# Window attention on one core: the opening's weight DMAs, context rounding and first products in another order

**Profiler page.** The page is one execution under the profiler, slowest core; times in us unless marked ns, Lnnn a source line. Parts: engine busy times, 40 slices in busy tenths (PEclk is TensorE's granted clock), DMA queues, the critical chain, the costliest instruction groups (busy, mean ns, idle before and its releaser), DMA issues.

```text
span 128.5 us, 2815 instructions
## 1 busy us (share of the span) xinstructions
PE 121.1 (94%) x926; PEld 114.7 (89%) x926; DVE 103.5 (81%) x192; ACT 97.6 (76%) x240; POOL 86.9 (68%) x62
## 2 busy tenths in 40 slices
PE   6999999799999999999999999999999999997970
PEld 6799889699997989998999899989999999996860
DVE  3893699958996997979797979796979798899660
ACT  4464898858997979988998889887988889672400
POOL 5008390836669494989598959895989894949800
PEclk9999999769999999999999999999999999999997
DMA  3994224760865598645883487448991202020243
GB/s 58 269 379 136 87 82 115 204 257 0 296 142 138 132 233 293 179 149 144 264 190 144 129 270 190 151 133 263 199 348 52 82 0 82 5 82 0 82 162 101
DMA packets 11237, 19.98 MB, mean 155 GB/s; under 512 B 1728, under 2 KB 3008, under 8 KB 11216
## 3 DMA queue, kind: packets, MB, share of 16 engines
q1 hardware_dynamic: 10896, 19.31, 48.8%
q10 hardware_dynamic: 320, 0.43, 1.3%
HBM read 10.03 MB, written 4.19 MB: 111 GB/s over the span
## 4 chain that ended last, share of the span: by engine, by line
PE 82%; DVE 6%; ACT 3%; DMA 3%; issue 2%; SPq 0%; DVEq 0%; ACTq 0%
PE q_ps L1341 18%; PE o_ps L1341 16%; PE a_ps L1418 13%; PE v_ps L1391 9%; PE k_ps L1391 8%; PE kv_ps L1341 8%; DMA cT<-ctx_cols 3%; PE a_ps L1358 2%; ACT v_sb L695 1%; PE k_ps L1418 1%; PE v_ps L1330 1%; PE v_ps L1358 1%; PE kv_ps L1370 1%; DVE table L980 1%; PE kv_ps L1358 1%
## 5 line engine op out<-in xcount | busy, mean ns | idle before, releaser
L509 POOL TENSOR_TENSOR wv<-v_sb,w_sb 128x1536 f32<-128x1536 f32 x14 | 39.5, 2820 | 2.5 <-DVE w_sb L1031 1.8
L499 POOL TENSOR_TENSOR xT_hl<-xT,xT_hl 128x512 fp32r<-128x512 f32 x16 | 20.8, 1297 | 29.6 <-ACT xT_hl L664 29.6
L1041 DVE TENSOR_TENSOR prod<-k_ps,q_sb 128x768 f32<-128x768 f32 x32 | 30.6, 956 | 7.6 <-PE k_ps L1391 6.8
L1341 PE MATMUL q_ps<-wq_hl,xT_hl 128*128 128x256 f32 x192 | 27.2, 293 | 0.0
L1341 PEld LDWEIGHTS q_ps<-wq_hl,xT_hl 128*128 128x128 f32 x192 | 25.6, 197 | 0.7 <-issue 0.2
L1049 DVE TENSOR_REDUCE score<-prod 128x96 f32<-128x1536 f32 x15 | 26.2, 1744 | 0.0
L695 ACT ACTIVATE v_sb<-v_ps 128x768 f32<-128x768 f32 x31 | 25.2, 814 | 1.2 <-PE v_ps L1391 0.9
L1341 PE MATMUL o_ps<-wo_hl,aT_hl 128*128 128x256 f32 x180 | 24.3, 284 | 0.0
L1341 PEld LDWEIGHTS o_ps<-wo_hl,aT_hl 128*128 128x128 f32 x180 | 22.9, 189 | 0.7
L1418 PE MATMUL a_ps<-ident,wv 128*128 128x128 f32 x168 | 20.6, 273 | 0.0
L1418 PEld LDWEIGHTS a_ps<-ident,wv 128*128 128x128 f32 x168 | 18.7, 140 | 0.0
(11 more groups left out here) (123 smaller groups left out, 155.3 us busy)
## 6 DMA issues: line engine op xcount, KB each, us to landing
xT<-x_cols SPq DMA_DIRECT2D x16, 256.0 KB, 3.1
x_sb<-x_rows SPq DMA_DIRECT2D x8, 512.0 KB, 4.1
out<-x_sb SPq DMA_DIRECT2D x15, 256.0 KB, 3.1
table<-kv_hi SPq DMA_DIRECT2D x21, 128.0 KB, 2.5
table<-kv_lo SPq DMA_DIRECT2D x21, 128.0 KB, 2.4
cT<-ctx_cols SPq DMA_DIRECT2D x1, 396.0 KB, 6.8
o_sb<-wkv ACTq DMA_DIRECT2D x1, 256.0 KB, 3.2
o_sb<-wkv SPq DMA_DIRECT2D x1, 256.0 KB, 4.5
```

The lines of the kernel that those rows point to most:

```text
L499: nc.gpsimd.tensor_tensor(xT_hl[:, g % 2, 1].rearrange("p s k t -> p (s k t)"), xT[:, g % 2].rearrange("p s k t -> p (s k t)"), xT_hl[:, g ...
L509: nc.gpsimd.tensor_tensor(wv[:, g % 2, :].rearrange("p (a d) -> p a d", d=HD), v_sb[:, g % 2, :].rearrange("p (a d) -> p a d", d=HD), w_sb ...
L1041: nc.vector.tensor_tensor(prod[:, s, :].rearrange("p (j d) -> p j d", j=WIN), k_win[:, 0:WIN * D].rearrange("p (j d) -> p j d", j=WIN), q_ ...
L1341: last = nc.tensor.matmul(to, columns[:, x, k, :], weights_hl[:, y, k, :], start=(n == 0 and k == 0), stop=(n == len(PARTS) - 1 and k == K ...
```

**Starting point.**

| what | value |
|---|---|
| time, median of 3 runs | 130.69 us (130.44 to 130.83) |
| the profiled execution's own time | 130.27 us |
| its span in the trace | 128.5 us |
| PE busy | 121.1 us, 94% of the span |
| DVE / ACT / POOL busy | 103.5 / 97.6 / 86.9 us |
| the chain that ended last, by engine | PE 82%, DVE 6%, ACT 3%, DMA 3% |
| time on SP or ACT for one DMA issue in the opening | 0.38 to 0.47 us |
| first fetch of keys starts on PE | 14.16 us |
| first `product` starts on DVE | 14.86 us |
| granted TensorE clock, 0 to 24 us | 1.00 |
| granted TensorE clock, 24 to 28 us | 0.57 |

**Task.**

```python
# x (8, 512, 256), ctx (8, 512, 256), idx (8, 512) with values 0..63; 16 heads of 16
q  = split(rmsnorm(x, gamma_q) @ Wq.T)
kn = rmsnorm(ctx, gamma_kv)
k  = split(kn @ Wk.T)
v  = split(kn @ Wv.T)
mask   = abs(ctx_pos - idx) <= 1            # each token sees three context rows
scores = einsum('bhqd,bhkd->bhqk', q, k) / sqrt(16)
w      = where(mask, square(relu(scores)), 0)
out    = einsum('bhqk,bhkd->bhqd', w / maximum(w.sum(-1), 1e-6), v)
return x + merge_heads(out) @ Wo.T
```

**Modification.** ACT issues both halves of `wkv` first of all; SP issues the gammas, then batch 0 and 1's context columns (one place later than before), the index rows that ACT issued before, the query weights and the first token columns, and then waits until both halves of `wkv` have landed before it issues rows, further columns, contexts and `wo`. The rounding of batch 0's columns (`first_columns_high`) goes from ACT to POOL. ACT rounds both halves of `wkv` before its first square root. On DVE the index rows are made after the norm's steps, and the copy to `first_rms` comes before the split of `wq`. On PE the products with the high part of the weights go by chunk k, outermost, and the three small `shifted_ps` matmuls come before the products with the low part of the weights.

```diff
--- before.py
+++ after.py
@@ -363,12 +363,16 @@
                 sp.dma_start(x_batch[:, b, :, :], x_rows[b]).then_inc(x_loaded, 16)
 
             sp.dma_start(idx_sb[:, :], idx_all).then_inc(idx_here, 16)
+            sp.dma_start(gamma_sb[:, :, :], gammas).then_inc(gamma_here, 16)
             sp.dma_start(cT[:, 0:AHEAD, :],
                          ctx_cols[0:AHEAD, 1].rearrange("b p k r -> p b (k r)")).then_inc(ctx_first, 16)
-            sp.dma_start(gamma_sb[:, :, :], gammas).then_inc(gamma_here, 16)
-            sp.dma_start(wkv_raw[:, 1, :], wkv[:, 1, :]).then_inc(wkv_here[1], 16)
+            for n in range(2):
+                sp.dma_start(spread_i32[32 * n:32 * n + B, :], idx_cols).then_inc(spread_here, 16)
             sp.dma_start(wq_raw[:, :, :], wq).then_inc(wq_here, 16)
             load_columns(0)
+
+            for k in range(KC):
+                sp.wait_ge(wkv_here[k], 16)
             load_rows(0)
             load_columns(1)
             sp.dma_start(cT[:, AHEAD:B, :],
@@ -494,6 +498,12 @@
                                             cT[:, first:end, :].rearrange("p u n -> p (u n)"),
                                             cT[:, first:end, :].rearrange("p u n -> p (u n)"), ALU.mult).then_inc(cT_squared, 1)
 
+                def first_columns_high(j):
+                    pool.wait_ge(ctx_first, 16)
+                    nc.gpsimd.tensor_copy(first_hl[:, 0, j, :, :].rearrange("p k (h r) -> p k h r", h=2),
+                                          first_cT[:, :, j:j + BLK].unsqueeze(2).to_broadcast([P, KC, 2, BLK])).then_inc(
+                        first_cT_high, 1)
+
                 def columns_low(g):
                     pool.wait_ge(cols_high, g + 1)
                     nc.gpsimd.tensor_tensor(xT_hl[:, g % 2, 1].rearrange("p s k t -> p (s k t)"),
@@ -538,6 +548,8 @@
                     rows = x_sb[:, 2 * g:2 * g + 2, :].rearrange("p i d -> p (i d)")
                     nc.gpsimd.tensor_tensor(rows, o_sb[:, g % 2, :], rows, ALU.add).then_inc(pair_res, 1)
 
+                for j in range(WIN):
+                    first_columns_high(j)
                 columns_low(0)
                 square_context(AHEAD, B, ctx_loaded)
                 columns_low(1)
@@ -594,12 +606,11 @@
 
         @block.scalar
         def _(act):
+            for k in range(KC):
+                act.dma_start(wkv_raw[:, k, :], wkv[:, k, :]).then_inc(wkv_here[k], 16)
             act.wait_ge(ones_ready, 1)
 
             nc.scalar.activation(c_root[0:1, 0:1], ones[0:1, 0:1], ACT.Sqrt)
-            act.dma_start(wkv_raw[:, 0, :], wkv[:, 0, :]).then_inc(wkv_here[0], 16)
-            for n in range(2):
-                act.dma_start(spread_i32[32 * n:32 * n + B, :], idx_cols).then_inc(spread_here, 16)
 
             def ctx_sqrt(g, slots):
                 act.wait_ge(ctx_var, g + 1)
@@ -638,12 +649,6 @@
                         act.wait_ge(table_loaded, (u - 1) * 32 * WIN)
                     nc.scalar.activation(kv_hi[:, :], kv_ps[0:ROWS, :], ACT.Copy,
                                          scale=c_rms[:, u:u + 1]).then_inc(hi_ready, 1)
-
-                def first_columns_high(j):
-                    act.wait_ge(ctx_first, 16)
-                    nc.scalar.activation(first_hl[:, 0, j, :, :].rearrange("p k (h r) -> p k h r", h=2),
-                                         first_cT[:, :, j:j + BLK].unsqueeze(2).to_broadcast([P, KC, 2, BLK]),
-                                         ACT.Copy).then_inc(first_cT_high, 1)
 
                 def first_keys_high(j):
                     act.wait_ge(first_k_ready, j + 1)
@@ -733,11 +738,9 @@
                 act.wait_ge(ctx_first, 16)
                 nc.scalar.activation(cT_sq[:, 0:AHEAD, :, :].rearrange("p u k r -> p (u k r)"),
                                      cT[:, 0:AHEAD, :].rearrange("p u n -> p (u n)"), ACT.Square).then_inc(cT_squared, 1)
-                for j in range(WIN):
-                    first_columns_high(j)
                 wkv_hi(0)
+                wkv_hi(1)
                 ctx_sqrt(0, slice(0, AHEAD))
-                wkv_hi(1)
                 context_root_square(0, slice(0, AHEAD))
                 wq_hi()
                 columns_high(0)
@@ -1097,21 +1100,22 @@
                                                    ALU.mult, ALU.mult).then_inc(spread_ready, 1)
                     nc.vector.tensor_copy(spread_mv[32:32 + B, :], spread_i32[32:32 + B, :]).then_inc(spread_ready, 1)
 
-                spread_rows()
+                first_columns_low(0)
+                first_columns_low(1)
                 dve.wait_ge(squares_summed, 1)
                 ctx_variance(0, slice(0, AHEAD), k_win[0:ROWS, 0:AHEAD])
-                for j in range(WIN):
-                    first_columns_low(j)
+                first_columns_low(2)
                 norms = ctx_norms(0, slice(0, AHEAD))
                 wkv_low(0)
                 norms[0]()
                 wkv_low(1)
                 for step in norms[1:]:
                     step()
+                spread_rows()
+                dve.wait_ge(shifted, 1)
+                nc.vector.tensor_copy(first_rms[:, :], shifted_ps).then_inc(first_rms_ready, 1)
                 wq_low(0)
                 wq_low(1)
-                dve.wait_ge(shifted, 1)
-                nc.vector.tensor_copy(first_rms[:, :], shifted_ps).then_inc(first_rms_ready, 1)
                 for j in range(WIN):
                     first_keys_low(j)
 
@@ -1444,18 +1448,22 @@
 
                 sum_squares(0, AHEAD, 0, k_win, 1)
                 keep_warm(3, v_win)
-                pe.wait_ge(wkv_high, KC)
-                for j in range(WIN):
-                    pe.wait_ge(first_cT_split, j + 1)
-                    first_products(first_keys[j], j, 0, [0, 1])
-                pe.wait_ge(wkv_split, KC)
-                for j in range(WIN):
-                    first_products(first_keys[j], j, 0, [2]).then_inc(first_k_ready, 1)
+                for k in range(KC):
+                    pe.wait_ge(wkv_high, k + 1)
+                    for j in range(WIN):
+                        if k == 0:
+                            pe.wait_ge(first_cT_split, j + 1)
+                        for x in range(2):
+                            nc.tensor.matmul(first_keys[j], first_hl[:, x, j, k, :], wkv_hl[:, 0, k, 0:D],
+                                             start=(k == 0 and x == 0), stop=False)
                 pe.wait_ge(ctx_rms, 1)
                 pe.wait_ge(shift_ready, 1)
                 for j in range(WIN):
                     last = nc.tensor.matmul(shifted_ps[:, j:j + 1], shift[0:ROWS, j, :], c_rms[:, 0:1], start=True, stop=True)
                 last.then_inc(shifted, 1)
+                pe.wait_ge(wkv_split, KC)
+                for j in range(WIN):
+                    first_products(first_keys[j], j, 0, [2]).then_inc(first_k_ready, 1)
                 spread(0)
                 pe.wait_ge(wq_split, KC)
                 pe.wait_ge(first_rms_ready, 1)
```

**Outcome.** Slower: a run takes 0.93% more time than it did.

The changed kernel takes 131.75 us (median of 26 executions, 129.33 to 133.51) against 130.26 us of the kernel before (26 executions, 128.24 to 131.00). It is slower: ratio 1.0093, 95% interval 1.0048 to 1.0137. Of the changed kernel's 26 executions 20 lie above 131.00 us, the highest that the kernel before reached.

What follows compares the result with a forecast made beforehand. After the opening TensorE was taken to bound the kernel (chain of waits 82% PE), so only the first product's start could move: 0.35 us gained less 0.15 to 0.2 for later contexts, about 0.2 us, giving 130.5 us, likely 129.8 to 131.2.

Steps and rivals of the forecast that it cites:

- the split was priced at its old duration: On DVE, between the scale's copy and the table's low parts: query weights' split takes 0.88 us, low parts start about 12.2 us.
- a copy 0.80 us earlier: On PE, small matmuls no longer wait for the low products (10.55 to 11.35 us), so the table's scale is ready 0.80 us sooner.
- the sum: Opening up to the first product: 0.35 us gained less some 0.15 to 0.2 for later contexts, a gain of about 0.2 us.
- The landings: Head of the chain: contexts issued one place later, about 0.45 us, sharing DMA with 512 KB of weights, land 0.1 to 0.4 us later.
- the forecast's gain of 0.35 us: At the first product: query still ends near 13.9 us, its 0.60 us copy at 14.5, so that product gains about 0.35 us.
- The forecast's own strongest case to the other side: In the opening: contexts land 0.8 us later behind the weights, everything up to the first fetch moves too, time about 131.2 us.
- the 14.51 us that the forecast adds up to: Start of the first product, 14.86 us before, with the forecast gain of about 0.35 us.
- The change acts on what lies before the first product: The change can act only by moving the start of the PE-bound stretch: first fetch of keys 14.16 us, first product 14.86 us.
- The earlier weights: In the opening: they buy little, since the weights' second half is rounded at 7.57 us already, before the warming matmuls end.
- a gain of the forecast's size: Whole kernel: a gain of about 0.2 us; chance of faster by over 0.3% was 0.36.

**Why the prediction was wrong.**

The forecast was 130.5 us, a small gain, in a range that ended at 131.2; the median is 131.75 us, 1.5 us above the kernel before (130.26 in the same number of executions; the forecast counted from 130.69).

**The main cause.** On VectorE the split of the query weights was moved behind the copy that makes the table's scale. There it is on the way to the first query, and there it meets POOL's squares of the later contexts. In the changed kernel's trace it took 2.05 us instead of 0.88 and the first query could not start before 14.67 us (12.18 before). The executions side with this, each kernel against 130.06 to 130.26 us of before:

| kernel | median, us | executions above 131.00 us |
|---|---|---|
| before | 130.26, 130.06, 130.24 | 0 of 72 |
| changed | 131.75 | 20 of 26 |
| changed, VectorE's order put back | 130.25 | 3 of 12 |
| changed, POOL's squares moved off the split's way | 130.52 | 3 of 12 |
| changed, DMA issues put back | 131.17 | 3 of 6 |
| changed, TensorE's order put back | 132.00 | 5 of 6 |
| changed, VectorE's order and DMA issues put back | 129.70 | 4 of 12 |
| before, split of the query weights moved behind the copy | 131.93 | 7 of 12 |

The ratios to before do not separate these kernels: 1.0093 (1.0048 to 1.0137) for the whole change, 1.004 (0.9996 to 1.0084) with VectorE's order put back, 1.0062 (1.0012 to 1.0112) with the squares moved, 1.0023 (0.9939 to 1.0106) with the late split alone.

That POOL holds the split is shown more closely by the traces. When the split began, 1.36 us of a POOL operation were left in the changed kernel, 0.80 with the late split alone, 0.44 with the issues put back and 0.32 with TensorE's order put back; its first half took 1.16, 0.61, 0.24 and 0.12 us more than its usual 0.48. With the squares moved nothing was left, and it took 0.48.

**The step that failed first: the split was priced at its old duration.** The forecast saw that the split would stand between the copy and the table's low parts, and put 0.88 us on it, from a stretch in which it had run ahead of POOL's work. It took this to end at about 12.2 us and said that the query would start no later than before. Already the trace of before spoke against the price, with POOL's squares just where the split was to go:

```profile
11.54 1.51 POOL L493 TENSOR_TENSOR c_rows<-cT 128x792 f32<-128x792 f32 x1
```

A moved operation has to be priced with what runs beside its new place. And even at 0.88 us it would not have been free: the forecast held it against a copy 0.80 us earlier, and the copy came 0.44 us later than before (12.39 us, 11.95 before).

**TensorE's pace was missing from the sum.** Up to 10.6 us in the trace of before, and up to 16.6 in that of the changed kernel, matmuls of 256 columns came every 0.21 us (four in 0.85), which is the lower level, 1.2 GHz; after that every 0.12 (twelve in 1.43), close to what 2.4 GHz gives, though the granted clock in the profile reads 1.00 in both stretches. So the three small matmuls took 1.09 us instead of 0.58, and the first query's twelve 2.54 instead of 1.67. The Trainium skill, page TensorE: Matmul & The Clock Gate, section What's actually happening, describes a gate that holds the array at 1.2 GHz until it has been busy and frees it to 2.4 GHz; the paces of 0.21 and 0.12 us agree with the two levels. That the fast pace came so late need not belong to the change: with only POOL's squares moved, which leaves the work of the first 11 us as it is, it came at 10.5 us, and with TensorE's order put back at 12.2. With the late split alone, too, the query took 2.54 us, but there the granted clock stood at 0.50 from 14.2 to 17.6 us, a stretch that the kernel before has at 24.3 to 27.7. There the first product came 2.11 us later and the span grew by 1.3 us only, so that most of what the query lost was not lost in the end.

**The landings were sized too small.** The forecast had the contexts 0.1 to 0.4 us later. They were 0.78 us later (ACT's first square at 5.68 instead of 4.90 us): 0.46 of it because their DMA was issued later (1.73 us instead of 1.27), which alone is more than the forecast allowed, and 0.3 because the DMA took 3.9 us instead of 3.6. The squares on PE started at 6.16 instead of 5.38, and the forecast's gain of 0.35 us was gone by this alone. It also overlooked the indices, whose landing took 2.8 us instead of 1.8 and held TensorE as long as the contexts did. With the issues alone put back the squares started at 5.22 us, though the median was still 131.17. The forecast's own strongest case to the other side was this one, contexts 0.8 us later and 131.2 us; its condition came true, and the time was 0.55 us longer still.

In the profiled execution the first product came 3.37 us later than the 14.51 us that the forecast adds up to. The landings make 0.78 of that, the split 1.17, the small matmuls' pace 0.51, the query's 0.87. This execution took 133.18 us; the median one lost about half as much, so all four can hardly come together in it.

**What held.** The change acts on what lies before the first product: that came 3.02 us later and the span grew by 2.9. The earlier weights bought nothing that a trace shows. And the small matmuls ahead of the low products do not cost, and by the medians they save a little: with TensorE's order put back the kernel took 132.00 us. With that order kept and the issues put back the first product started at 14.21 us, 0.65 earlier than before, and at 14.60 us with VectorE's order put back as well, so a gain of the forecast's size can be seen in single traces, whose pace differs too.

**What stays open.** How often in the changed kernel the split meets the squares in full: executions from 129.33 to 133.51 us occur, and the trace shows one, of 133.18 us. With the copy at 11.57 us, 0.8 us earlier, as in the traces with VectorE's order put back and with the squares moved, the split could be nearly done before POOL starts at 12.43 us. Likewise, with the late split alone five of twelve executions were no slower than before, and no trace shows one of them. And a quarter to a third of the executions lie at 131.5 us or above with VectorE's order put back, with the squares moved, and with VectorE's order and the issues put back, where the kernel before has none: the rest of the change (POOL's rounding, the order of the products) is not cleared of these. A late fast pace would fit, but no trace shows one of them.

**What to carry to other kernels.**

When an operation moves, look first at what POOL does in the new place: a VectorE operation with two SBUF inputs, put beside a POOL operation of 1.5 us, took its own 0.9 us plus nearly all that was left of the other. Keep preparation that nothing yet waits for (here a split of weights that had landed) ahead of the copy that starts the critical stretch, even if the copy looks more urgent. And when the opening of one trace is compared with that of another, read the matmuls' pace from their start-to-start times as well as the granted clock: here it differed between executions by more than the change that was to be measured, and a stretch at the lower level can stand earlier in one trace and later in the other.

**What the runs showed of the hardware that was not expected.**

- Apart from the end of the span, TensorE's granted clock fell to 0.50 once in seven of the eight traces, and the place differs: 24.3 to 27.7 us in the kernel before, 26.8 to 30.2 in the changed one, 14.2 to 17.6 with the late split alone, where TensorE had stood idle for 1.32 us and then run four matmuls at the fast pace; with the issues put back, never. With TensorE's order put back it stood idle for 0.94 us ahead of the first query, and the query kept its 1.71 us.
- How long a POOL operation holds VectorE goes by what is left of it: 1.36, 0.80, 0.44 and 0.32 us left held the first half of the split for 1.16, 0.61, 0.24 and 0.12 us. Operations with one of their two big inputs in PSUM kept their 0.49 us beside the same squares; a conversion of indices with one input took 1.44 us instead of 0.42.
- A DMA of 16 KB, issued at 0.82 us, landed after 2.5 to 2.8 us in the four traces in which another engine issued two DMAs of 256 KB from 0.83 us on, and after 1.6 to 1.8 us in the four in which it issued one, at 1.05 us.
